# From the heads to the first feed-forward: last head pair's bank, first layer norm and first feed-forward round rearranged

**Profile.** The page is one execution under the profiler, slowest core; times in us unless marked ns, Lnnn a source line. Parts: engine busy times, 40 slices in busy tenths (PEclk is TensorE's granted clock), DMA queues, the critical chain, the costliest instruction groups (busy, mean ns, idle before and its releaser), DMA issues.

```text
span 1446.3 us, 30160 instructions
## 1 busy us (share of the span) xinstructions
PE 1415.7 (98%) x8737; PEld 1252.6 (87%) x8737; DVE 1025.5 (71%) x2520; ACT 890.5 (62%) x2446; POOL 784.4 (54%) x827
## 2 busy tenths in 40 slices
PE   8999999999899999999999999999999999999997
PEld 7899999998687878889889889889889889889786
DVE  5899999998778785665665665665665665565766
ACT  5788888887555556565555565555556555556611
POOL 2655555555232338576575575565665665665521
PEclk9999999999999999999999999999999999999999
DMA  5533333322345300101101101001001001000201
GB/s 181 163 96 90 96 91 97 93 71 50 116 142 158 109 30 30 59 30 37 50 29 48 39 29 57 30 29 58 29 29 58 29 29 58 29 29 30 80 23 38
DMA packets 56170, 92.85 MB, mean 64 GB/s; under 512 B 6080, under 2 KB 27072, under 8 KB 56128
## 3 DMA queue, kind: packets, MB, share of 16 engines
q1 hardware_dynamic: 56128, 92.33, 21.6%
HBM read 81.82 MB, written 2.10 MB: 58 GB/s over the span
## 4 chain that ended last, share of the span: by engine, by line
PE 92%; DVE 3%; issue 2%; ACT 1%; POOL 1%; DMA 1%; SPq 0%; POOLq 0%; DVEq 0%; ACTq 0%
PE c_bv L101 7%; PE c_bv L102 7%; PE c_bv L103 7%; PE c_bx L101 4%; PE c_bx L103 4%; PE c_bx L102 4%; PE h_bo L867 4%; PE c_by L103 4%; PE c_by L101 4%; PE c_by L102 4%; PE h_bt L856 4%; PE c_bt L1987 3%; PE h_bo L1265 2%; PE a_acc L1265 2%; PE h_bs L101 2%; PE h_bs L103 2%
## 5 line engine op out<-in xcount | busy, mean ns | idle before, releaser
L578 POOL TENSOR_TENSOR h_pr<-h_pr,h_rinv 128x512 f32<-128x512 f32 x128 | 133.4, 1042 | 150.7 <-DVE h_rinv L720 148.4
L1552 POOL TENSOR_TENSOR c_qk<-g_y,c_qk 128x512 fp32r<-128x512 f32 x96 | 124.0, 1291 | 147.4 <-ACT c_qk L1655 147.4
L1411 POOL TENSOR_TENSOR b_sw_lo<-b_slots,b_sw_hi 128x512 fp32r<-128x512 f32 (+1 forms) x128 | 148.7, 1162 | 10.2
L1409 POOL CAST b_sw_hi<-b_slots 128x512 fp32r<-128x512 f32 (+1 forms) x128 | 73.2, 572 | 149.3 <-DMA b_slots<-in_w_qk 131.1
L101 PE MATMUL c_bv<-b_wv_hi,g_xT_hi 128*128 128x256 f32 x496 | 138.7, 280 | 1.5 <-DVE g_xT_lo L1020 1.5
L102 PE MATMUL c_bv<-b_wv_lo,g_xT_hi 128*128 128x256 f32 x496 | 138.8, 280 | 0.0
L103 PE MATMUL c_bv<-b_wv_hi,g_xT_lo 128*128 128x256 f32 x496 | 138.6, 279 | 0.0
L1754 DVE TENSOR_TENSOR c_bo<-c_bo,g_wo 128x128 f32<-128x128 f32 x128 | 38.2, 299 | 122.0 <-ACT g_wo L1630 117.4
L1655 ACT ACTIVATE c_qk<-g_y 128x512 fp32r<-128x512 f32 x96 | 60.7, 632 | 104.0 <-DVE g_y L1791 73.5
L620 ACT ACTIVATE h_pr<-h_bs,h_nmax 128x256 f32<-128x256 f32 x256 | 119.0, 478 | 2.5 <-DVE h_nmax L715 2.4
L1620 ACT ACTIVATE c_pr<-c_pr,c_rinv 128x128 f32<-128x128 f32 (+1 forms) x256 | 101.9, 448 | 8.1 <-DVE c_rinv L1744 8.1
(11 more groups left out here) (438 smaller groups left out, 5199.2 us busy)
## 6 DMA issues: line engine op xcount, KB each, us to landing
f_wi<-in_w_ffn SPq DMA_DIRECT2D x66, 256.0 KB, 2.7
b_slots<-in_w_qk SPq DMA_DIRECT2D x64, 256.0 KB, 3.0
a_w<-in_w_head SPq DMA_DIRECT2D x28, 352.0 KB, 2.9
h_part<-in_w_ffn SPq DMA_DIRECT2D x32, 264.0 KB, 2.7
h_o_mix<-h_o_hi SPq DMA_DIRECT2D x64, 128.0 KB, 2.2
b_raw_v<-in_w_v SPq DMA_DIRECT2D x16, 512.0 KB, 4.6
b_raw_o<-in_w_o SPq DMA_DIRECT2D x16, 512.0 KB, 4.5
b_ffn_w<-in_w_ffn SPq DMA_DIRECT2D x4, 576.0 KB, 5.5
```

Of the source, the lines that this page charges most:

```text
L578: pool.tensor_tensor(pr[b][:, :, :], pr[b][:, :, :], rinv[b][:, :][:, :, None].to_broadcast([P, 2, S]), ALU.mult)\
L1409: pool.tensor_copy(self.sw[0][:, a:b], self.slots[:, a:b]).then_inc(self.s_whi, 1)
L1411: pool.tensor_tensor(self.sw[1][:, a:b], self.slots[:, a:b], f32(self.sw[0][:, a:b]), ALU.subtract)\
L1552: pool.tensor_tensor(lo, src, f32(hi), ALU.subtract).then_inc(s_sumlo, 1)
```

**Timings so far.**

| | before |
|---|---|
| time, median of 3 (lowest to highest) | 1446.91 us (1446.76 to 1447.45) |
| profiled execution: time / span | 1448.11 / 1446.3 us |
| mean granted TensorE clock | 0.994 of full |
| busy: PE / VectorE / ScalarE / GpSimd | 1415.7 (98%) / 1025.5 (71%) / 890.5 (62%) / 784.4 us (54%) |
| chain that ended last: PE / VectorE / issue | 92% / 3% / 2% |
| PE's waits for FFN0's low weight parts, 380 to 480 us (view of the waits) | 1.7 us (2 times, `h_bs`) and 0.4 us (once, `h_bo`) |
| first FFN0 product | starts at 378.05 us |

**Task.**

```python
def L0_attn(x):                       # 32 heads, latent queries and values (KV_LORA = 64)
    ...
    attn = softmax(scores / sqrt(192))
    o = einsum('bhqk,bhkv->bhqv', attn, v)
    return einsum('bhsv,Hv->bsH', o, Wo) + bo

def L0_ffn(x):                        # integer weights in -128..127, I = 1376
    gate = silu(einsum('bsh,ih->bsi', x, gate_wq * gate_scale[:, None]))
    up = einsum('bsh,ih->bsi', x, up_wq * up_scale[:, None])
    return einsum('bsi,hi->bsh', gate * up, down_wq * down_scale[:, None])

x = layernorm(x + L0_attn(x))         # "first norm"
x = layernorm(x + L0_ffn(x))
x = layernorm(x + L1_attn(x))
x = layernorm(x + L1_ffn(x))
```

**Modification.** The values of the last pair (two of the last rounds) go to the bank `bs[1]`, which the scores no longer need, instead of to `bo`. The last two pairs are no longer copied by a DMA; a third product (`project_last`) takes the place of the copied half, with low parts of the values' weights that GpSimd makes beforehand. The first norm makes statistics, power and scaling for tiles 0, 1 and then 2, 3 instead of for four at once, and steps of VectorE and PE in the last rounds are put in another order. FFN0's first round is computed for tokens 0 to 255 (`first_wide(0)`), then tiles 2 and 3 are transposed, then tokens 256 to 511 follow. On the branch for small integers PE waits for the weights' high part only; ScalarE waits for the low part of the round before. The splits of FFN0's first weights move: the high parts behind the last sum, the low parts behind the splits of all four tiles. GpSimd adds `g_y` only after the split of tile 3. Calls of `spread` and `power` that only get new arguments are cut here.

```diff
--- before.py
+++ after.py
@@ -478,6 +478,9 @@
             return (x, x[:, 2 * P:2 * P + KVL], x[:, 2 * P + KVL:2 * P + KVL + 2 * ROPE]
                     .rearrange("p (a n) -> p a n", a=2), x[:, W0 - 2 * P:W0].rearrange("p (a n) -> p a n", a=2))
 
+        def out_bank(p):
+            return bs[1] if isinstance(p, int) and p == NPAIR - 1 else bo
+
         def merged_weights(h):
             i = tail_index(h)
             return (gms, gb) if i is None else (tail["gms"][i], tail["gb"][i])
@@ -519,13 +522,13 @@
                     sp.dma_start(f32(o[par][1][KVL:P, :]), f32(o[par][0][0:KVL, :])).then_inc(s_odup[par], 16)
 
                 def ahead(h):
-                    if has(h - 3, NH):
+                    if has(h - 3, NH - 1):
                         duplicate(2 * h - 6, 0)
                     if has(h, TAIL0):
                         fetch(h)
                     if has(h - 2, TAIL0):
                         fetch_wv(h - 2)
-                    if has(h - 3, NH):
+                    if has(h - 3, NH - 1):
                         duplicate(2 * h - 5, 1)
                     if has(h - 1, NH):
                         fetch_part(h - 1)
@@ -592,13 +595,20 @@
                         split_wv(h - 1)
                     if b % 2 and isinstance(h, int) and has(2 * (h - TAIL0 - 1) + b // 2, TAIL):
                         split_wv(TAIL0 + 2 * (h - TAIL0 - 1) + b // 2)
+                    if isinstance(s, int) and s == NS - 1:
+                        pool.wait_ge(s_om, 2 * TAIL0)
+                        for i in range(2):
+                            pool.tensor_tensor(wvs[0:KVL, i, :], tail["wv"][0:KVL, TAIL - 2 + i, :],
+                                               f32(tail["wvs"][TAIL - 2 + i][0:KVL, 0, :]), ALU.subtract)\
+                                .then_inc(s_wvl, 1)
 
                 lat.constants(pool)
                 rope_part(0)
                 scaled(0, 0)
                 run(pool, round_)
                 pool.wait_ge(lat.s_pre, NT + 1)
-                norm.power(pool, 0)
+                norm.power(pool, 0, 2)
+                norm.power(pool, 2, 4)
                 gpsimd(pool)
 
             @block.scalar
@@ -628,7 +638,7 @@
 
                 def outs(p, par):
                     act.wait_ge(s_pv, 2 * p + 2)
-                    act.activation(o[par][0][:, :], bo[:, :], ACT.Identity).then_inc(s_ohi, 1)
+                    act.activation(o[par][0][:, :], out_bank(p)[:, :], ACT.Identity).then_inc(s_ohi, 1)
 
                 def summed(act, c):
                     act.wait_ge(lat.s_clo, 3)
@@ -660,9 +670,6 @@
                         query(p, 1 - b // 2, head)
                     if has(s, NS) and not (isinstance(s, int) and s < 2):
                         exps(s, b)
-                    if isinstance(s, int) and s == NS + 1:
-                        act.preload_act_table(ACT.Silu)
-                        ffn.first_hi(act)
 
                 lat.tokens_hi(act)
                 for i in range(3):
@@ -678,12 +685,15 @@
                 query(1, 1, 0)
                 exps(1, 1)
                 run(act, round_)
+                act.preload_act_table(ACT.Silu)
                 summed(act, 1)
+                ffn.first_hi(act)
+                for j in range(2):
+                    norm.hi(act, j, turned)
                 for j in range(4):
+                    out_y(j)
+                for j in range(2, 4):
                     norm.hi(act, j, turned)
-                    if j:
-                        out_y(j - 1)
-                out_y(3)
                 scalar(act)
 
             @block.vector
@@ -726,7 +736,8 @@
 
                 def outs(p, par):
                     dve.wait_ge(s_ohi, p + 1)
-                    dve.tensor_tensor(o[par][1][0:KVL, :], bo[0:KVL, :], f32(o[par][0][0:KVL, :]), ALU.subtract)\
+                    dve.tensor_tensor(o[par][1][0:KVL, :], out_bank(p)[0:KVL, :], f32(o[par][0][0:KVL, :]),
+                                      ALU.subtract)\
                        .then_inc(s_olo, 1)
 
                 def round_(h, b):
@@ -734,6 +745,9 @@
                     _, p, head, c = at(h, b, 2)
                     asked = b % 2 == 0 and has(p, NPAIR) and not (isinstance(p, int) and p == 1)
                     fresh = merged_next(h, b - 1)[0] if b % 2 else None
+                    if isinstance(s, int) and s > NS - 1:
+                        last_round(s - NS)
+                        return
                     if has(s - 1, NS) and not (isinstance(s, int) and s in (1, 2)):
                         inverse(s - 1, (b - 1) % 4)
                     if has(s, NS) and not (isinstance(s, int) and s < 2):
@@ -750,6 +764,9 @@
                         merged_lo(fresh)
                     if has(s - 2, NS):
                         probs(s - 2, (b - 2) % 4)
+                    if isinstance(s, int) and s == NS - 1:
+                        dve.wait_ge(s_mag, NH)
+                        dve.tensor_reduce(g["mag1"][:, :], g["mag"][:, :], AX, ALU.max).then_inc(s_mag1, 1)
                     if asked and c == 0:
                         query(p, 1 - b // 2, head)
                     if fresh is not None:
@@ -758,17 +775,29 @@
                         dve.wait_ge(s_part, 16 * h + 16)
                         dve.tensor_reduce(g["mag"][:, bass.ds(h, 1)], part[:, :], AX, ALU.max,
                                           apply_absolute_value=True).then_inc(s_mag, 1)
-                    if isinstance(s, int) and s == NS:
-                        dve.wait_ge(s_mag, NH)
-                        dve.tensor_reduce(g["mag1"][:, :], g["mag"][:, :], AX, ALU.max).then_inc(s_mag1, 1)
-                        for j in range(2):
-                            add(j)
-                    if isinstance(s, int) and s == NS + 1:
+
+                def last_round(d):
+                    if d == 0:
+                        inverse(NS - 1, 3)
+                        add(0)
+                        probs(NS - 2, 2)
+                        norm.stats(dve, 0, (s_add, 1))
                         largest()
-                        norm.stats(dve, 0, (s_add, 1))
+                    elif d == 1:
+                        add(1)
+                        probs(NS - 1, 3)
                         norm.stats(dve, 1, (s_add, 2))
+                        norm.spread(dve, 0, 2)
+                        outs(NPAIR - 2, 0)
+                    elif d == 3:
+                        add(2)
+                        outs(NPAIR - 1, 1)
+                        norm.scale(dve, 0)
+                        add(3)
+                        norm.scale(dve, 1)
                         for j in range(2, 4):
-                            add(j)
+                            norm.stats(dve, j, (s_add, j + 1))
+                        norm.spread(dve, 2, 4)
 
                 def add(j):
                     dve.wait_ge(lat.s_pre, NT + 1)
@@ -800,14 +829,13 @@
                 query(1, 1, 0)
                 lat.value_bias(dve)
                 run(dve, round_)
+                for j in range(2):
+                    norm.lo(dve, j, turned)
                 for j in range(2, 4):
-                    norm.stats(dve, j, (s_add, j + 1))
-                norm.spread(dve, 0)
+                    norm.scale(dve, j)
+                for j in range(2, 4):
+                    norm.lo(dve, j, turned)
                 ffn.first_lo(dve)
-                for j in range(4):
-                    norm.scale(dve, j)
-                for j in range(4):
-                    norm.lo(dve, j, turned)
                 vector(dve)
 
             @block.tensor
@@ -860,14 +888,31 @@
                 def values(s, p, b, c):
                     pe.wait_ge(s_tlo, s + 1)
                     if b % 2 == 0:
-                        need(pe, s_olo, p)
-                    out = bo[:, (b % 2) * S:(b % 2 + 1) * S]
+                        if isinstance(p, int) and p == NPAIR - 1:
+                            pe.wait_ge(s_exp, NS)
+                        else:
+                            need(pe, s_olo, p)
+                    out = out_bank(p)[:, (b % 2) * S:(b % 2 + 1) * S]
                     for kt in range(2):
                         for j in range(2):
                             m = pe.matmul(out, cs[:, 2 * (2 * c + b % 2) + kt, :], pt[b][j][:, kt, :],
                                           start=(b % 2 == 0 and kt == 0 and j == 0), stop=(kt == 1 and j == 1),
                                           skip_group_check=True)
                     m.then_inc(s_pv, 1)
+
+                def project_last(h, p, par, c):
+
+                    i = tail_index(h)
+                    x = tail["wvs"][i]
+                    pe.wait_ge(s_wvl, NH + 2)
+                    pe.wait_ge(s_ohi, p + 1)
+                    pe.matmul(acc[c][:, :], x[:, 0, :], o[par][0][:, :], start=False, stop=False,
+                              skip_group_check=True)
```

(124 more changed lines are left out.)

**After the run.** New time over old: 0.9979, so close to no change.

| | before | changed |
|---|---|---|
| time, median (lowest to highest) | 1447.23 us (1445.29 to 1448.35 but for one of 1996.02) | 1443.90 us (1442.23 to 1446.48) |
| ratio | 1 | 0.9979, 95% interval 0.9972 to 0.9986 |
| profiled execution: time / span | 1448.11 / 1446.3 us | 1443.71 / 1441.9 us |
| mean granted TensorE clock | 0.994 | 0.997 |

What follows compares the result with a forecast made beforehand. PE was taken to bound the kernel nearly everywhere except the hand-over from the heads to FFN0. Gains of 3.5 us at round 1 and 1.2 us of later waits sum to 4.7 us, giving 1442.2 us, range 1439.7 to 1445.0.

Steps and rivals of the forecast that it cites:

- The lower clock costs about 2 us: Hand-over from heads to FFN0: PE, idle for most of 5 us, then runs at clock 0.50 for 4 us, costing about 2 us more.
- The last sum comes 3 us earlier and tile 3 is split near 375 us: End of the heads: last sum about 3 us earlier, split of tile 3 near 375 us instead of 378.
- the two added products: Last pairs' projection: the change adds two short products of about 0.23 us each.
- The copy wait of 2.51 us is removed: Before the last pair's projection: PE's 2.51 us idle fits the copy DMA's 2.2 us, and the change removes it.
- The loads of round 1 become the last thing to end: FFN0: low parts behind tile 3's split delay round 1's loads; it starts near 378.9 us instead of 382.41, 3.5 us gained.
- Its own terms, 375.5, 2.9 and 0.6 us: Before FFN0's round 1: loads start about 375.5 us, land 2.9 us later, and the high part takes 0.6 us.
- The 5 us that the dependences alone were said to give: Start of FFN0's round 1: dependences alone would give 5 us; the forecast gain was less, 3.5 us.
- Waiting for high parts only saves 1.2 us of later waits: FFN0's later rounds: waiting for high parts only takes 1.2 us of the 1.7 us of waits for low parts.
- The strongest way to the other side: Around FFN0's rounds 0 and 1: new idle stretches of 1.5 and 2 us drop the clock, rounds slip; kernel takes 1448 us.

**Why the prediction had the direction right and the gain too large.**

Times below are counted from the reference transposes, the same event in every trace: PE's transposes that wait for GpSimd ahead of the last two rounds of the heads (356.77 us before, 355.19 us in the changed kernel). Each comes from one profiled execution of its kernel. Round 0 and round 1 are FFN0's first and second round.

**The main cause.** The change made the kernel 3.0 us faster (ratio 0.9979, interval 0.9972 to 0.9986), mainly because TensorE keeps 2.4 GHz through the hand-over from the heads to FFN0. Before, it idled 2.51 and 2.19 us with 0.7 us of work between and then worked at a granted clock of 0.50 for about 5 us. In the kernel before, with four useless products put into these two stretches and nothing else changed, the clock stayed at 1.00 and the time fell to 0.9984 of before (interval 0.9975 to 0.9994), 2.3 us; round 1 came 1.95 us earlier, of the 2.48 us that the whole change moves it. The remaining 0.53 us comes from the new order of work: it brings the first transpose of a normed tile 2.56 us forward, but round 1 then starts 11.93 us after it, against 9.90 us in the filled kernel. Undoing one part of the change, the copies of the last two pairs or the norm in pairs of tiles, delayed the next event by only 0.8 and 1.1 us, but the clock fell to 0.50 and both kernels ended at 0.9996 and 0.9994 of before. No run keeps the whole new order at the lower clock, so the share of the clock rests on the filled kernel and on these two. The Trainium skill (TensorE: Matmul & The Clock Gate, "What's actually happening") tells of the same two levels, 1.2 GHz after idling and 2.4 GHz when busy; the traces agree, with four transposes at 0.85 us a tile at the lower level and 0.44 us at the upper.

**The lower clock costs about 2 us: right.** The kernel before with its idle stretches filled measured it: 1.95 us at round 1.

**The last sum comes 3 us earlier and tile 3 is split near 375 us: too hopeful.** The copy of the last sum out of its bank, `os`, starts 9.53 us after the reference transposes instead of 11.70 us, 2.17 us earlier. The split of tile 3 ends at 374.34 us, but that the number looks right is chance, since the profiled execution was 1.6 us ahead at its start; counted from the reference transposes the split came 2.07 us earlier, where 3 us was forecast (377.99 us to about 375 us at an unmoved start). One term behind this was mis-sized: the two added products were put at 0.23 us each. The six products of the last two pairs took 2.0 us instead of 1.4 us, as the four steps behind the second of them were 0.32 to 0.43 us long where products of 64 and of 128 rows are mixed. With all of them over 128 rows they followed at 0.23 us, but the last one then waited for VectorE's low part, and the sum came only 0.29 us earlier. So 0.29 us of the missing 0.8 us is shown to come from the mixed rows; the rest stays open.

**The copy wait of 2.51 us is removed: right, but it was not what ended the stage.** In the kernel with filled idle time the first transpose came 13.79 us after the reference transposes, against 13.80 us, whatever PE did ahead of it: VectorE's statistics and GpSimd's power ended there, and the copy ran beside them. Putting the copies back into the changed kernel made the last sum 0.77 us later, not 2.5 us. Most of what the copy wait cost was its share in the idle time ahead of the lower clock.

**The loads of round 1 become the last thing to end: right.** PE waits 1.77 us before round 1, and the chain of waits runs through split, low part, a load of 2.58 us and a high part of 0.64 us. With the low parts made ahead of the splits, that wait fell to 0.49 us and round 1 came 1.30 us earlier (ratio 0.9974, interval 0.9964 to 0.9985). Round 1 was forecast 3.5 us earlier; it came 2.48 us earlier, and 0.9 us of the difference was already there at the split of the step above. Its own terms, 375.5, 2.9 and 0.6 us, make 379.0 us and not 378.9 us; that round 1 began at 378.35 us in the changed kernel again owes 1.6 us to the early start of that execution. The 5 us that the dependences alone were said to give did not show: even with the low parts made early, round 1 came 3.78 us earlier than before.

**Waiting for high parts only saves 1.2 us of later waits: half of it.** The two waits of 0.73 and 0.97 us for the low part are gone, but at the place of the second PE now waits 1.06 us for VectorE's `g_y`. From round 1 to the next block 0.54 us was saved. Where it counts for more is round 1 itself: with the waits for low parts back, PE idled 3.10 us there, the clock fell, and the whole gain was gone (ratio 1.0001, interval 0.9992 to 1.0011). The forecast missed that this part protects the clock.

**Sum.** 2.48 us to round 1 and 0.54 us behind it make 3.02 us, against 3.5 and 1.2 us forecast; the ratio of times gives 3.0 us where 4.7 us was forecast. The median of 1443.9 us lies inside the stated range, 1439.7 to 1445.0 us. The strongest way to the other side, new idle stretches that drop the clock, did not occur: the stretches came (1.57 and 1.77 us, where 1.5 and 2 us were named), but the clock stood at 1.00.

**What to carry to other kernels.**

Read TensorE's granted clock in the windows behind each idle stretch before a price is put on a wait: here 4.7 us of idle time cost about 2 us more afterwards, and four useless products in the gap bought 2.3 us. Parts of a change that fill one gap do not have prices that add, as each one missing may bring the clock down. When work is moved behind a new event, ask what it released: the low parts moved behind the last split also held back the loads of the next round, for 1.3 us.

**What the runs showed of the hardware.**

- TensorE's granted clock fell to 0.50 behind waits of 2.51 and 2.19 us with 0.70 us of work between them (kernel before), behind 1.33 and 0.84 us with 0.70 us between (copies put back), behind 0.84 and 0.95 us with 1.1 us between (norm of four tiles), and behind a wait of 3.10 us (waits for low parts put back). It stayed at 1.00 in the changed kernel, with a wait of 0.84 us and, some 8 us on, waits of 1.57 and 1.77 us with 2.2 us of work between them. So the longest wait or the sum of the waits does not tell these cases apart: 1.79 us in two waits was followed by 0.50, 3.34 us in two was not.
- VectorE and GpSimd slow each other on two-input work from SBUF: two `f_w_lo` subtractions took 1.28 us with GpSimd idle and 2.38 us beside its `g_res` additions; four of these took 6.27 us then, 1.57 us each, against 1.26 us for one in the kernel before with no such subtraction beside it. The Trainium skill (SBUF — State Buffer, "Who interferes with whom") says that a VectorE instruction with two inputs in SBUF contends with a GpSimd instruction that reads SBUF; these rows agree.
- Products of 64 rows are no cheaper than those of 128 rows (0.39 us at the least for both), and a mix of the two is dearer: steps of 0.32 to 0.43 us from product to product against 0.23 us. In the mix the weight load for a 64-row product started 0.43 us after the start of the 128-row product before it (363.89 and 363.46 us); with all over 128 rows the load started together with the product before it (364.66 us both). The Trainium skill (TensorE: Matmul & The Clock Gate, "LDWEIGHTS (loading the stationary operand)") says that a load's time goes by the columns, not the rows; the loads of 64 and of 128 rows took 0.18 and 0.19 us here.
